# Moving lane copies between the scans and the row add to the matrix engine in a three-layer graph kernel

### What does this kernel compute?

```python
def _egnn_conv(x, src, dst, edge_attr, W_msg, W_edge, W_root, b):        # layers 0 and 1
    msg = x[src] @ W_msg + edge_attr @ W_edge                             # edge_attr: 32 wide
    agg = jax.ops.segment_max(msg, dst, num_segments=x.shape[0])
    agg = jnp.where(jnp.isneginf(agg), 0.0, agg)
    return agg + x @ W_root + b

h = jax.nn.relu(edge_attr @ W1.T + b1)                                    # layer 2, edge_attr: 17 wide
w = h @ W2.T + b2
msg = w * x[src]
agg = jax.ops.segment_sum(msg, dst, num_segments=x.shape[0])
return jax.nn.relu(x @ Ws.T + bs + agg @ Wn.T + bn)
...
h = jnp.maximum(_layernorm(x, axis=-1), 0.0)
x = x + two_leaky_relu_convolutions(h)
h = jnp.maximum(_layernorm(x, axis=-1), 0.0)
x = x + layer2(h)
```

### What does the change do?

In layers 0 and 1 VectorE no longer joins the gathered rows: a matmul with the identity adds them to the edge term in PSUM, the scan reads PSUM, and the buffer of rows is free once TensorE has added it. TensorE makes a batch's edge term one batch ahead, then adds the rows of the current batch, then counts the one-hots of the batch before (layer 0). VectorE's lanes of the next pass are split over the three batches; their indices are loaded ahead of the wait for the term, four of them are copied between the scan steps and the others ahead of the first step. VectorE takes 32, 40 and 40 lanes (28, 32 and 36 before) and ScalarE the rest. SyncE loads VectorE's indices in three pieces in each pass.

```diff
@@ -48,8 +48,9 @@
 MAX_REGS = 32
-ACT_COLS = [[(0, 36), (36, 68), (68, 100)], [(0, 32), (32, 64), (64, 96)], [(0, 32), (32, 64), (64, 92)]]
-DVE_COLS = [(100, 128), (96, 128), (92, 128)]
+ACT_COLS = [[(0, 32), (32, 64), (64, 96)], [(0, 32), (32, 60), (60, 88)], [(0, 32), (32, 60), (60, 88)]]
+DVE_COLS = [[(96, 108), (108, 120), (120, 128)], [(88, 104), (104, 116), (116, 128)],
+            [(88, 104), (104, 116), (116, 128)]]
 HEAD, TAIL = 3, 2
 PAIRS = (ITERS - HEAD - TAIL) // 2
 COL_R, COL_C = RING - 1, SB - 1
...
@@ -444,13 +449,14 @@
                                      ).then_inc(dumped[r], 16)
                         if first and r == 0:
-                            sp.wait_ge(dve_copied[k], 1)
-                            load_idx(1, *DVE_COLS[k], dve_idx_loaded)
-                        if ahead and r == RING - 1:
-                            sp.wait_ge(dve_copied[k], i + 2)
+                            sp.wait_ge(dve_copied[k], RING)
+                            for q in range(RING):
+                                load_idx(1, *DVE_COLS[k][q], dve_idx_loaded[q])
+                        if ahead:
+                            sp.wait_ge(dve_copied[k], (i + 1) * RING + r + 1)
                             sp.sem_inc(idx_turn, 1)
-                            load_idx(i + 2, *DVE_COLS[k], dve_idx_loaded)
+                            load_idx(i + 2, *DVE_COLS[k][r], dve_idx_loaded[r])
                 body(0, True, True, True)
                 with sp.Fori(1, ITERS - 2) as i:
...
@@ -493,7 +499,7 @@
                         pool.wait_ge(src_loaded[r], (k * ITERS + i + 1) * 16)
                         if not first:
-                            pool.wait_ge(scanned[k], (i - 1) * RING + r + 1)
+                            pool.wait_ge(scanned[k] if k == 2 else term_ready[k], (i - 1) * RING + r + 1)
                         pool.sem_inc(gather_turn, 1)
                         for c in range(POOL_TILES[r]):
                             pool.indirect_dma_start(
...
@@ -634,33 +640,51 @@
                     nc.tensor.matmul(count_ps[0:HI, 0:P], zeros_b[:, 0:HI], zeros_b[:, :], start=True, stop=False)
+                def edge_terms(i, r, first):
+                    pe.wait_ge(attr_loaded[r], (k * ITERS + i + 1) * 16)
+                    if not first:
+                        pe.wait_ge(scanned[k], (i - 1) * RING + r + 1)
+                    for c in range(SB):
+                        nc.tensor.matmul(term[r][:, c * D:c * D + D], attr_ring[0:DE0, r, c * P:c * P + P],
+                                         (wt["w1_edge"], wt["w2_edge"])[k][:, :], start=c == 0, stop=False)
+                def add_rows(i, r, side):
+                    pe.wait_ge(gathered[k][r], (i + 1) * 16 * POOL_TILES[r])
+                    cols = POOL_TILES[r] * D
+                    last = nc.tensor.matmul(term[r][:, 0:cols], ident[:, :], flat(rows_ring[:, r, 0:POOL_TILES[r], :]),
+                                            start=False, stop=r != COL_R)
+                    if r == COL_R:
+                        pe.wait_ge(act_copied[k], (i + 1) * RING)
+                        pe.wait_ge(dve_copied[k], (i + 1) * RING)
+                        last = nc.tensor.matmul(term[r][:, COL_C * D:COL_C * D + D], col_rows[:, side, :],
+                                                MSG_W[k][:, :], start=False, stop=True)
+                    last.then_inc(term_ready[k], 1)
+                def count_nodes(i, r):
+                    pe.wait_ge(s_hot, i * RING + r + 1)
+                    for c in range(SB):
+                        last = nc.tensor.matmul(count_ps[0:HI, 0:P], hi_hot[:, r, c, :], lo_hot[:, r, c, :],
+                                                start=False, stop=False)
+                    last.then_inc(s_hist, 1)
                 def layer01(i, side, first, early, last_one):
-                    w = (wt["w1_edge"], wt["w2_edge"])[k]
                     for r in range(RING):
-                        pe.wait_ge(attr_loaded[r], (k * ITERS + i + 1) * 16)
-                        if not first:
-                            pe.wait_ge(scanned[k] if r == COL_R else combined[k], (i - 1) * RING + r + 1)
-                        for c in range(SB):
-                            joined = (r, c) == (COL_R, COL_C)
-                            last = nc.tensor.matmul(term[r][:, c * D:c * D + D],
-                                                    attr_ring[0:DE0, r, c * P:c * P + P], w[:, :],
-                                                    start=True, stop=not joined)
-                        if r == COL_R:
-                            pe.wait_ge(act_copied[k], (i + 1) * RING)
-                            pe.wait_ge(dve_copied[k], i + 1)
-                            last = nc.tensor.matmul(term[r][:, COL_C * D:COL_C * D + D], col_rows[:, side, :],
-                                                    MSG_W[k][:, :], start=False, stop=True)
-                        last.then_inc(term_ready[k], 1)
-                        if k == 0:
-                            pe.wait_ge(s_hot, i * RING + r + 1)
-                            for c in range(SB):
-                                last = nc.tensor.matmul(count_ps[0:HI, 0:P], hi_hot[:, r, c, :],
-                                                        lo_hot[:, r, c, :], start=False, stop=False)
-                            last.then_inc(s_hist, 1)
+                        if r + 1 < RING:
+                            edge_terms(i, r + 1, first)
+                        elif not last_one:
+                            edge_terms(i + 1, 0, False)
+                        add_rows(i, r, side)
+                        if k == 0 and r > 0:
+                            count_nodes(i, r - 1)
+                        elif k == 0 and not first:
+                            count_nodes(i - 1, RING - 1)
+                    if k == 0 and last_one:
+                        count_nodes(i, RING - 1)
                 def hidden(i, r, first):
...
@@ -1004,21 +1029,26 @@
             def edge_phase(k):
-                join, op0, op1 = (ALU.mult, ALU.mult, ALU.add) if k == 2 else (ALU.add, ALU.add, ALU.max)
+                op0, op1 = (ALU.mult, ALU.add) if k == 2 else (ALU.add, ALU.max)
                 if k == 2:
                     v.tensor_scalar(keep[:, :], keep[:, :], 0.0, None, ALU.is_ge)
                 v.memset(state_ring[:, RING - 1, SB - 1, :], 0.0).then_inc(state_init[k], 1)
                 dve.wait_ge(state_init[k], 1)
-                def copy_lanes(i, side, early):
-                    dve.wait_ge(dve_idx_loaded, (k * ITERS + i + 1) * 16)
+                def load_lanes(i, r, early):
+                    dve.wait_ge(dve_idx_loaded[r], (k * ITERS + i + 1) * 16)
                     if not early:
                         dve.wait_ge(term_ready[k], (i - 2) * RING + COL_R + 1)
                     dve.sem_inc(dve_turn, 1)
-                    copy_columns(mybir.EngineType.DVE, v.tensor_copy, side, *DVE_COLS[k]
-                                 ).then_inc(dve_copied[k], 1)
+                    begin, end = DVE_COLS[k][r]
+                    return list(zip(range(begin, end), load_columns(mybir.EngineType.DVE, begin, end)))
+                def copy_lanes(side, lanes):
+                    for lane, col in lanes:
+                        last = v.tensor_copy(col_rows[:, side, lane:lane + 1], feat_all[0:D, bass.ds(col, 1)])
+                    return last
                 def body(i, side, first, early, last_one):
                     for r in range(RING):
...
@@ -1035,17 +1065,23 @@
                                             iota_ps[:, None, 0:HI].to_broadcast([P, SB, HI]), ALU.is_equal
                                             ).then_inc(s_hot, 1)
+                        lanes = []
+                        if not last_one and not (first and r == 0):
+                            lanes = load_lanes(i + 1, r, first)
                         dve.wait_ge(term_ready[k], b + 1)
-                        dve.wait_ge(gathered[k][r], (i + 1) * 16 * POOL_TILES[r])
-                        cols = POOL_TILES[r] * D
-                        mixed = rows_ring[:, r, 0:POOL_TILES[r], :]
-                        if k == 2 and r == COL_R:
-                            v.tensor_copy(rows_ring[:, r, COL_C, :], turned_ps[:, 0:D]).then_inc(cols_kept, 1)
-                            dve.wait_ge(cols_kept, i + 1)
-                            cols, mixed = BD, rows_ring[:, r]
-                        v.tensor_tensor(flat(mixed), term[r][:, 0:cols], flat(mixed), join
-                                        ).then_inc(combined[k], 1)
-                        dve.wait_ge(combined[k], b + 1)
+                        if k == 2:
+                            dve.wait_ge(gathered[k][r], (i + 1) * 16 * POOL_TILES[r])
+                            if r == COL_R:
+                                v.tensor_copy(rows_ring[:, r, COL_C, :], turned_ps[:, 0:D]).then_inc(cols_kept, 1)
```

(37 more changed lines are left out.)

### Where does the old version spend its time?

The page is one execution under the profiler, slowest core; times in us unless marked ns, Lnnn a source line. Parts: engine busy times, 40 slices in busy tenths (PEclk is TensorE's granted clock), DMA queues, the critical chain, the costliest instruction groups (busy, mean ns, idle before and its releaser), DMA issues.

```text
span 12066.7 us, 328361 instructions
## 1 busy us (share of the span) xinstructions
PE 7396.0 (61%) x27810; PEld 5840.1 (48%) x27810; DVE 7806.0 (65%) x34583; ACT 6785.3 (56%) x63450; POOL 8867.0 (73%) x9339
## 2 busy tenths in 40 slices
PE   5555555555555644444444444448888888888888
PEld 5444444444444644444444444445555555555556
DVE  7777777777777465555555555556666666666663
ACT  5555555555555355555555555546666666666664
POOL 5777777777777677777777777777777777777776
DMA  3333333333333233333333333333333333333333
GB/s 98 93 92 94 92 93 93 93 93 92 93 93 93 79 97 97 98 96 97 97 96 97 97 97 96 97 80 89 91 91 90 90 91 91 91 90 90 91 91 79
DMA packets 1073814, 1116.60 MB, mean 93 GB/s; under 512 B 614571, under 2 KB 862349, under 8 KB 1071815
## 3 DMA queue, kind: packets, MB, share of 16 engines
q0 software_dynamic: 298560, 459.19, 17.9%
q1 hardware_dynamic: 773398, 642.94, 17.1%
q10 hardware_dynamic: 112, 0.04, 0.0%
HBM read 606.03 MB, written 495.01 MB: 91 GB/s over the span
## 4 chain that ended last, share of the span: by engine, by line
DVE 27%; issue 26%; POOL 25%; DVEq 10%; DMA 8%; PE 3%; SPq 1%; ACT 0%; POOLq 0%; ACTq 0%
POOL rows_ring L499 23%; DVE state_ring L1064 11%; DVEq L336 7%; DMA rows_ring<-table,src_ring 6%; DVE col_rows L340 6%; DVE rows_ring L1046 5%; DVE hi_hot L1034 3%; DVEq L1064 2%; PE bank L647 2%; POOL agg L534 2%; DMA src_ring<-in_src 1%; PE bank L661 1%; DVE lo_hot L1032 0%; DVEq L1060 0%; DMA idx_row<-in_src 0%
## 5 line engine op out<-in xcount | busy, mean ns | idle before, releaser
L499 POOL DMA_INDIRECT rows_ring<-table,src_ring x9030 | 8564.2, 948 | 3057.8 <-issue 2578.7
L340 ACT COPY col_rows<-feat_all 96x1 f32 x61920 | 6043.2, 187 | 4560.8 <-issue 4399.3
L647 PE MATMUL bank<-w_edge_sb,attr_ring 32*128 32x96 f32 x12900 | 3151.8, 427 | 1318.7 <-DMA attr_ring<-in_ea 1049.8
L1064 DVE SCALAR_TENSOR_TENSOR state_ring<-state_ring,keep,rows_ring 128x96 f32<-128x96 f32 x9245 | 2970.4, 321 | 1412.3 <-DVE rows_ring L1046 198.7
L647 PEld LDWEIGHTS bank<-w_edge_sb,attr_ring 32*128 32x128 f32 x12900 | 2842.6, 324 | 1548.4 <-issue 972.2
L340 DVE COPY col_rows<-feat_all 96x1 f32 x20640 | 2397.8, 150 | 1660.9 <-issue 864.6
L1046 DVE TENSOR_TENSOR rows_ring<-bank,rows_ring 128x480 f32<-128x480 f32 (+1 forms) x1935 | 1224.1, 633 | 757.8 <-DMA rows_ring<-table,src_ring 725.1
L671 PE MATMUL bank<-attr_ring,w_h_sb 18*96 18x512 f32 x1290 | 1299.8, 1109 | 480.1 <-DMA attr_ring<-in_ea 392.4
L661 PE MATMUL bank<-lo_hot,hi_hot 128*98 128x128 bf16 x3225 | 496.4, 319 | 1786.0 <-DVE hi_hot L1034 1786.0
L689 PE MATMUL bank<-w_e_sb,hid_ring 97*128 97x96 f32 x6450 | 1556.6, 428 | 0.0
L689 PEld LDWEIGHTS bank<-w_e_sb,hid_ring 97*128 97x128 f32 x6450 | 1440.5, 331 | 119.2 <-issue 118.4
(11 more groups left out here) (106 smaller groups left out, 1521.6 us busy)
## 6 DMA issues: line engine op xcount, KB each, us to landing
running<-state_ring SPq DMA_DIRECT2D x1935, 240.0 KB
rows_ring<-table,src_ring POOLq DMA_INDIRECT x9030
attr_ring<-in_ea SPq DMA_DIRECT2D x1290, 80.0 KB
src_ring<-in_src SPq DMA_DIRECT2D x1935, 2.5 KB
attr_ring<-in_ea SPq DMA_DIRECT2D x645, 45.0 KB
idx_row<-in_src SPq DMA_DIRECT2D x1720, 0.1 KB
table<-store SPq DMA_DIRECT2D x28, 336.0 KB, 2.2
idx_row<-in_src SPq DMA_DIRECT2D x430, 0.1 KB
```

What stands on the lines that cost most here:

```text
L340: last = copy(col_rows[:, side, lane:lane + 1], feat_all[0:D, bass.ds(col, 1)])
L499: pool.indirect_dma_start(rows_ring[:, r, c, :], None, table[k][:, :], bass.IndirectOffsetOnAxis(ap=src_ring[:, r, c:c + 1], axis=0),).the ...
L647: last = nc.tensor.matmul(term[r][:, c * D:c * D + D], attr_ring[0:DE0, r, c * P:c * P + P], w[:, :], start=True, stop=not joined)
L1064: v.scalar_tensor_tensor(out=state_ring[:, r, c, :], in0=before_this, scalar=keep[:, bass.ds(b * SB + c, 1)], in1=row, op0=op0, op1=op1).t ...
```

### How fast was the old version?

| | us |
|---|---|
| median of 3 runs | 12068.06 (12064.28 to 12068.78) |
| the profiled execution | 12068.72, span 12066.7 |
| busy: GpSimd (POOL) | 8867.0 (73%) |
| busy: VectorE (DVE) | 7806.0 (65%) |
| busy: TensorE matmul (PE) | 7396.0 (61%) |
| busy: ScalarE (ACT) | 6785.3 (56%) |
| chain that ended last, by engine | DVE 27%, issue 26%, POOL 25%, DVEq 10%, DMA 8%, PE 3% |

### Faster or slower?

New time over old: 0.9845, so faster.

The changed kernel takes 11872.78 us (median of 4 runs, 11872.0 to 11894.18) against 12066.17 us (4 runs) of the kernel before: a ratio of 0.9845, 95% interval 0.9828 to 0.9862, or 193 us less. The profiled execution is the longest of the four, 11894.18 us with a span of 11892.5 us; the other three are 22 us shorter, and no trace shows where.

What follows compares the result with a forecast made beforehand. GpSimd's 14 gathers set a floor of about 17.5 us a pass, with full VectorE holding layer 0 above it; 153 us from layer 0 and some 20 us from layers 1 and 2 sum to 173 us, giving 11895 us, range 11830 to 12030.

Steps and rivals of the forecast that it cites:

- That VectorE was full: Layer 0: VectorE 13.7 us busy a pass, plus 2.2 us of index loads and gaps between dependent scan steps.
- That GpSimd's pace is a floor: Every edge stage: 14 gathers, each busy about 0.946 us and 0.30 us apart, need about 17.5 us a pass.
- the joins that left VectorE: Layers 0 and 1: three joins of 0.633 us leave VectorE, about 1.9 us a pass.
- the index load hidden behind the one-hots: VectorE: most of the index load, 2.2 us a pass before the lane block, is hidden behind the one-hots.
- the copies in the gaps of the scans: VectorE: part of the lane copies fit in the gaps between scan steps; no separate size given.
- Early release of the rows: Layer 0: rows are freed before the scan, for which GpSimd had waited 106.2 us in 109 passes.
- Layer 0 was given 153 us: Layer 0: a pass falls from 18.36 to about 17.65 us, 0.71 x 215 = 153 us.
- Layers 1 and 2 were given 20 us: Layers 1 and 2: 0.05 and 0.15 us a pass to give, some 20 us together.
- Layer 2's share: Layer 2: 0.15 us a pass to give, from a window read as 17.65 us a pass.
- TensorE was given 15.7 us busy a pass: TensorE: rises from 10.1 us by three adds to 15.7 us a pass, which fits, though narrowly.
- The slower story: TensorE waits in order for rows; add, lanes, scan chain: 18.8 us a pass layer 0, 17.9 layer 1, about 12240; slower 0.10.
- The adds: TensorE: three row adds a pass, about 2 us each for two batches and 1.6 us for the third.

### Why was the prediction right?

**The forecast.** It said 11895 us, in a range of 11830 to 12030; the chip gave 11872.8 us, 1.55% faster (ratio 0.9845, interval 0.9828 to 0.9862). The main cause: in layer 0 VectorE's sequence of a pass was longer than the 14 gathers of GpSimd, and the change shortened it until the gathers set the pace. A pass of layer 0 went from 18.36 to 17.50 us; from the first to the last gather the layer takes 179.2 us less (3774.5 against 3953.7 us), and the two profiled spans differ by 174.2 us.

**That VectorE was full** was read from GpSimd's waits for scans together with VectorE's busy time and index loads, and it holds. In the kernel before VectorE's idle time in layer 0 was that of its own index loads and operations; it waited for no other engine. Giving VectorE four more lanes and ScalarE four fewer, with nothing else changed, cost 207 us (ratio 1.0171). Moving only the histogram in TensorE's order cut TensorE's wait for one-hots from 900 to 634 us in 2000 us and left the time as it was (0.9999).

**That GpSimd's pace is a floor** holds too. After the change its 14 gathers of a pass follow one another at 1.25 us, in layer 0 with no gap above 0.3 us, and in all eight kernels a gather of an edge stage took 943 to 951 ns in the mean. The Trainium skill (DMA: Bandwidth & Descriptors, section SWDGE vs HWDGE vs iDMA) says that VectorE in its 2-port mode can lock GpSimd out of the descriptor rings it writes. No run here shows that, and no trace says which operations of VectorE run in that mode: a gather of layer 0 took 946 ns in the mean with VectorE 75% busy before the change, and 946 ns with VectorE 68% busy after it.

**The parts do not add up.** The prediction summed the joins that left VectorE (1.9 us a pass), the index load hidden behind the one-hots and the copies in the gaps of the scans, and expected VectorE at about 15 us a pass, below the gathers. After the change VectorE waits about 4.0 us a pass for TensorE's terms (788.7 us in 197 passes), so its own sequence is about 13.5 us, an estimate, and some 4 us of what the change took out lie below the floor, where they gain nothing. With only the lanes moved, and VectorE still joining the rows, a pass took 17.51 us (ratio 0.9864); with only the row add on TensorE, and ScalarE's lanes cut from 100 to 96, it took 17.48 us (0.9843). Either part is nearly the whole gain, and the floor, not VectorE, sets how large it is.

**Early release of the rows**, which the prediction listed among the gains, is worth nothing measurable beside the rest of the change: with the gathers held until the scan, as before, the changed kernel stays at 0.9849.

**What was mis-sized.** That the sum came out so close is in part luck. The forecast gain was 173 us and the two profiled spans differ by 174.2 us, but the terms were off by more. Layer 0 was given 153 us, with a pass at 17.65 us, above the floor of 17.5 us for no reason that the prediction works out; it went to the floor, 17.50 us, and gained 179.2 us. Layers 1 and 2 were given 20 us; together they lost 2.4 us (1.8 us less in layer 1, 4.2 us more in layer 2), and the stretches outside the layers lost 2.6 us. These errors cancel to about 1 us. What still lies between the forecast and the median, 22 us, is about what the profiled execution was longer than the other three, and no trace places it.

Layer 2's share came from a misread window: it began at 8050 us, 87 us before the layer's first gather, and 56 of the 2896 GpSimd instructions that were counted as gathers belong to the node stage. From first to last gather the layer took 3775.6 us, 17.57 us a pass, already at the floor.

TensorE was given 15.7 us busy a pass and has 14.7. The adds cost what they were priced at, 5.6 us a pass (1102.0 us in 197 passes); but the records of successive matmuls overlap, so that the busy time is less than their sum. The slower story, TensorE as one chain of add, lanes and scan, did not come about; its add waits for rows that have not landed (554 us in 197 passes, 2.8 us a pass).

**A limit that the prediction did not see** lies under the split of the lanes. With the row add on TensorE and ScalarE's 100 lanes kept, a pass took 17.80 us (0.9891): TensorE then waited for ScalarE's columns, 261 us in 2000 us. Giving four of these lanes to VectorE, which cost 207 us in the kernel before, lets the add alone reach the floor (17.48 us).

### What carries over to other kernels?

When one engine has a fixed pace per pass, measure the others' sequence of a pass against it, register loads and dependency gaps included: an engine that is 75% busy can be full, and relieving it is worth only its excess over the pace. Take that pace from the first and last instruction of the stage, not from a window that may reach into the next one. Before work is moved between two engines, find which has the slack now; the same four lanes cost 207 us in one version and gained about 56 us in another, which was 133 us below the kernel before without the move and 189 us below it with the move, each measured on one chip with the kernel before.

### What did the runs show of the hardware?

A scan step that waits for the step before it starts 0.46 to 0.47 us after it, though its record is 0.31 us long, and a 96x1 copy set between two steps leaves that spacing as it was. The same copies in a row take about 0.12 us each, so the gap has room for one at no cost that shows. The Trainium skill (VectorE: DVE Perf Modes, section The DRAIN you can't avoid) says that the next operation starts only when VectorE's pipeline has emptied, and earlier where it is not held. The trace agrees with the second half: a copy, which waits for nothing, starts 0.23 us after the start of a scan step whose record is 0.31 us long, before that record ends.

An index load into registers costs VectorE 2.22 us for 28 indices and 2.58 us for 32 when nothing runs meanwhile, about 0.08 us each. Set ahead of a wait, the load of 12 indices takes 0.85 us and runs while two one-hot operations keep VectorE busy for 1.4 us; of VectorE's idle time before the copies, 13.0 us in 2000 us at most are left for it.

A float32 matmul with the identity over 480 columns takes 1.97 us in two instructions, at a granted clock of 1.00, the 2.4 GHz level.

One execution of the changed kernel had a mean granted TensorE clock of 0.663, between the levels of 1.2 and 2.4 GHz, and took 11873.41 us; two others, at 1.00, took 11872.0 and 11872.16 us. The lower clock cost nothing that shows. No trace of such an execution was kept, so where in it the clock was lower stays open.
